# Moving two transpose evictions ahead on ScalarE at the handover from attention to feed-forward

## The chip, the cores and the metric

The kernel runs on one Trainium2 chip, as one program on all eight of its cores. Each core computes one of the eight sequences of the batch and exchanges nothing with the others. The metric is the device time in microseconds of the slowest core; lower is better.

## What is computed

```python
def reference(x, w_q, b_q, w_k, b_k, w_v, b_v, k_0, v_0, W, b, lora_down, lora_up, down_aux, up_aux):
    # x: (8, 2048, 1024)
    q = x @ w_q.T + b_q                       # 129 columns
    k = concat([k_0], x @ w_k.T + b_k)
    v = concat([v_0], x @ w_v.T + b_v)
    a = x + softmax(q @ k.T) @ v
    x1 = layernorm(x + a)                     # 2x + attention
    weff = W + up_aux @ (lora_up @ (lora_down @ down_aux))
    return layernorm(x1 + x1 @ weff.T + b)
```

## The kernel before

Each core works on 2048 rows of 1024 values, cut into 16 blocks of 128 rows. Every engine has one instruction stream written out by hand, and they meet through counting semaphores: `t` is raised by TensorE, `v` by VectorE, `sc` by ScalarE. A wait is a comparison of such a counter with a constant, and the constants (T_TP, VC_RL, SCC_O1 and so on) are computed at the top of the file from the order in which the engine raises them. Each engine's own stream is in order, so an instruction behind a wait starts only after it.

The stages are: projections of q and k, then v (line 318); row maxima of the scores (line 344); the transposed scores and their exponentials (375, ScalarE 624 to 628), which go into the large buffer AR, called PT there; attention times v (403 to 405), 16 blocks of 51 matmuls; and the feed-forward part, a dense product of the transposed x1 with the effective weight (461) and the second layernorm. The change is at the handover between the last two.

In the attention stage (the loop over j at line 387 on TensorE), block j accumulates into PO[j % 2] (halves of the PSUM tensor pq) and its row sums into PL[j % 2] (halves of pv0). VectorE takes the reciprocal of the row sum (line 557). ScalarE scales PO by it into o1s (line 634). VectorE adds 2x (561, 563), takes the statistics (566 to 569) and raises the counter that is called VC_Y. ScalarE takes the square root of the variance (637). VectorE takes its reciprocal and writes the normalised block into X1f (572 to 577), counter VC_R1. Behind block 15 VectorE clears the buffer Bb (581), casts product A (583) and product B (586), and then adds the loaded weight W to each of eight products of the low-rank path (591).

TensorE's order behind the last attention block is the list _TORDER at line 57. "tp" j is the transposition of the normalised block j (line 444, eight 128x128 float32 transposes into pv1 for even j, into pv0 for odd j). "A", "B" and "ct" c are the low-rank products that make the effective weight (412, 419, 428); "ffn" j is the feed-forward product of block j:

```python
_TORDER = ([("tp", 0), ("tp", 1), ("A", 0), ("tp", 2), ("B", 0), ("tp", 3)]
           + [x for c in range(ND) for x in [("ct", c), ("tp", c + 4)]]
           + [("tp", 12), ("tp", 13), ("ffn", 0), ("tp", 14), ("ffn", 1), ("tp", 15)]
           + [("ffn", j) for j in range(2, NT)])
```

A transposed block is evicted by ScalarE into AR, called X1T there (lines 642 for even j, 646 and 649 for odd j, in two halves). A transposition j waits for the eviction of j - 2, since they share PSUM; A waits for the scaling of block 14, "ct" 1 for that of block 15; B waits for VectorE's cast of A, "ct" 0 and 1 for its cast of B, and later ones for VectorE's weight adds.

ScalarE's order behind the exponentials is first the loop at line 631 (scaling and square root of each of the 16 attention blocks) and then the list _SORDER at line 94: the evictions of blocks 0 to 13, and then for each block the second layernorm ("ln"), with the evictions of 14 and 15 in between.

The SP queue loads the rows of x and then the eight blocks of W: the first two wait for the statistics (VC_Y) of blocks 14 and 15, the others for the weight add two before. The GpSimd queue loads the low-rank factors once the last transposed scores are done (line 237).

Of the kernel before, what the change touches and what calls it, by code (L numbers as in the profile page):

```python
# [15 lines left out]
NT = 16  # L16
# [24 lines left out]
T0C, V0C, SC0C = T0B + NT, V_PACKT, SC0B + NT  # L41
# [1 line left out]
VC_RL = lambda j: V0C + 3 * j + 1  # L43
VC_Y = lambda j: V0C + 3 * j + 2
VC_R1 = lambda j: V0C + 3 * j + 3
SCC_O1 = lambda j: SC0C + 2 * j + 1
SCC_SQ = lambda j: SC0C + 2 * j + 2
DX_X = lambda j: 16 * (j // 2 + 1)
DX_WT = lambda c: 128 + 16 * (c // 2 + 1)
DX_OUT = lambda j: 192 + 16 * (j // 2 + 1)  # L50
# [1 line left out]
T0D, V0D, SC0D, DG0D = T0C + NT, V0C + 3 * NT, SC0C + 2 * NT, DG_E2SPLIT  # L52
# [11 lines left out]
_cnt = T0D  # L64
# [23 lines left out]
_cnt = V0D + 10  # L88
# [2 lines left out]
    _cnt += 1; _V_R2[_j] = _cnt  # L91
V_Z = lambda j: _V_Z[j]
V_R2 = lambda j: _V_R2[j]
_SORDER = [("tp", j) for j in range(14)]
for _j in range(NT):
    _SORDER.append(("ln", _j))
    if _j + 14 < NT:
        _SORDER.append(("tp", _j + 14))
_SC_TP = [0] * NT
_SCD_SQ = [0] * NT  # L100
_SCD_OUT = [0] * NT
_cnt = SC0D
for _k, _j in _SORDER:
    if _k == "tp":
        _cnt += 1; _SC_TP[_j] = _cnt
    else:
        _cnt += 1; _SCD_SQ[_j] = _cnt
        _cnt += 1; _SCD_OUT[_j] = _cnt
SC_TP = lambda j: _SC_TP[j]
SCD_SQ = lambda j: _SCD_SQ[j]  # L110
SCD_OUT = lambda j: _SCD_OUT[j]
# [5 lines left out]
def build_nc(debug=False):  # L117
# [29 lines left out]
    with es:  # L147
# [68 lines left out]
        with nc.Block() as blk:  # L216
# [64 lines left out]
            def _(te):  # L281
# [105 lines left out]
                for j in range(NT):  # L387
                    if j >= 2:
                        te.wait_ge(sc, SCC_O1(j - 2))
                        te.wait_ge(v, VC_RL(j - 2))  # L390
# [17 lines left out]
                def emit_A():  # L408
                    te.wait_ge(dgp, DGP_ALL)
                    te.wait_ge(sc, SCC_O1(NT - 2))  # L410
                    for n in range(2):
# [11 lines left out]
                def emit_ct(c):  # L423
                    if c == 1:
                        te.wait_ge(sc, SCC_O1(NT - 1))
                    te.wait_ge(v, V_B if c < 2 else V_WEFF(c - 2))
# [6 lines left out]
                def emit_tp(j):  # L433
# [3 lines left out]
                    if j >= 2:  # L437
                        te.wait_ge(sc, SC_TP(j - 2))
                    for b in range(ND):
# [10 lines left out]
                def emit_ffn(j):  # L450
                    if j == 0:
                        te.wait_ge(dgp, DGP_ALL)
                    te.wait_ge(sc, SC_TP(j))
                    if j < 2:
# [58 lines left out]
            def _(ve):  # L513
# [40 lines left out]
                for j in range(NT):  # L554
# [3 lines left out]
                    ve.drain().then_inc(v, 1)  # L558
                    ve.wait_ge(sc, SCC_O1(j))
                    ve.wait_ge(dx[j % 2], DX_X(j))  # L560
# [9 lines left out]
                    ve.drain().then_inc(v, 1)  # L570
                    ve.wait_ge(sc, SCC_SQ(j))
                    ve.reciprocal(r1p[p], sigs[p])
# [24 lines left out]
            @blk.scalar  # L597
            def _(s):
                s.wait_ge(v, V_ONES)
                s.activation(o1s[0][:, 0:1], epsc, AF.Identity,  # L600
                             bias=epsc, scale=1.0)
                s.activation(o1s[1][:, 0:1], epsc, AF.Copy)
                s.activation(ys[0][:, 0:1], epsc, AF.Exp)
                s.activation(ys[1][:, 0:1], epsc, AF.Sqrt, bias=epsc, scale=1.0)
                s.wait_ge(t, T_QM)
                s.wait_ge(v, V_ONES)
                s.wait_ge(dsy, DSY_PRO)
                s.activation(QmT[:, :], pq[:, :], AF.Identity,
                             bias=bcols[:, 0:1], scale=1.0).then_inc(sc, 1)
                s.wait_ge(t, T_KM)  # L610
                s.activation(KmT[:, 0:1024], pv[0][:, :], AF.Identity,
                             bias=bcols[:, 1:2], scale=1.0)
                s.activation(KmT[:, 1024:2048], pv[1][:, :], AF.Identity,
                             bias=bcols[:, 1:2], scale=1.0).then_inc(sc, 1)
                s.wait_ge(t, T_E2)
                s.activation(Qe2[0:2, :], pq[0:2, :], AF.Identity,
                             bias=bcols[0:2, 2:3], scale=1.0).then_inc(sc, 1)
                s.wait_ge(v, V_PACK)
                s.activation(packf[:, 16:32], psd[:, :], AF.Exp).then_inc(sc, 1)  # L619

                for tt in range(NT):
                    s.wait_ge(t, TB(tt))
                    if tt % 2 == 0:
                        s.activation(PT[:, tt * S:(tt + 1) * S], pq[:, :],  # L624
                                     AF.Exp).then_inc(sc, 1)
                    else:
                        s.activation(PT[:, tt * S: tt * S + 1024], pv[0][:, :], AF.Exp)
                        s.activation(PT[:, tt * S + 1024:(tt + 1) * S], pv[1][:, :],
                                     AF.Exp).then_inc(sc, 1)

                for j in range(NT):
                    p = j % 2
                    s.wait_ge(v, VC_RL(j))
                    s.activation(o1s[p][:, :], PO[p][:, :], AF.Identity,  # L634
                                 scale=rls[p]).then_inc(sc, 1)
                    s.wait_ge(v, VC_Y(j))
                    s.activation(sigs[p], mvp[p][:, 1:2], AF.Sqrt,
                                 bias=epsc, scale=1.0).then_inc(sc, 1)
                def s_tp(j):
                    s.wait_ge(t, T_TP(j))  # L640
                    if j % 2 == 0:
                        s.activation(
                            bass.AP(PT, j * 128, [[NT * S, 128], [S, ND], [1, 128]]),
                            TP0[:, :], AF.Copy).then_inc(sc, 1)
                    else:
                        s.activation(
                            bass.AP(PT, j * 128, [[NT * S, 128], [S, 4], [1, 128]]),
                            PL[0][:, :], AF.Copy)
                        s.activation(
                            bass.AP(PT, 4 * S + j * 128,  # L650
                                    [[NT * S, 128], [S, 4], [1, 128]]),
                            PL[1][:, :], AF.Copy).then_inc(sc, 1)

                def s_ln(j):
                    p = j % 2
                    s.wait_ge(v, V_Z(j))
                    s.activation(sigs[p], mvp[p][:, 1:2], AF.Sqrt,
                                 bias=epsc, scale=1.0).then_inc(sc, 1)
                    s.wait_ge(v, V_R2(j))
                    if j >= 2:  # L660
                        s.wait_ge(dx[j % 2], DX_OUT(j - 2))
                    if j == NT - 1:
                        s.activation(o1s[p][:, 0:512], xs[p][:, 0:512], AF.Identity,
                                     bias=nmrp[p], scale=r1p[p]).then_inc(sc, 1)
                        s.activation(o1s[p][:, 512:1024], xs[p][:, 512:1024],
                                     AF.Identity,
                                     bias=nmrp[p], scale=r1p[p]).then_inc(sc, 1)
                    else:
                        s.activation(o1s[p][:, :], xs[p][:, :], AF.Identity,  # L669
                                     bias=nmrp[p], scale=r1p[p]).then_inc(sc, 1)  # L670

                for k, j in _SORDER:
                    (s_tp if k == "tp" else s_ln)(j)


    return nc
# [66 lines left out]
```

## Time and profile before

| what | us |
|---|---|
| median of the runs shown | 456.86 |
| lowest and highest of them | 456.41, 457.3 |
| the profiled execution | 457.81 |
| its span, first to last instruction, slowest core (core 1) | 456.0 |
| spans of the eight cores | 447.5 to 456.0 |

The profile is of one execution; its rows are of the slowest core, core 1, where nothing else is said. Times in the rows are microseconds from the start of that core's span. PE is TensorE's matmul side, PEld its weight loads, DVE VectorE, ACT ScalarE, SPq the SP engine's queue; a q behind an engine is its sequencer (a drain or a semaphore instruction). The granted clock is given as a share of 2.4 GHz: 0.5 is 1.2 GHz.

### The profile page before, as it was taken

Reading aid. Unit: us, or ns where it says so; the run is one execution under the profiler, and the core shown is the slowest. Engines: PE = TensorE matmul, PEld = TensorE weight load, DVE = VectorE, ACT = ScalarE, POOL = GpSimd, SP = SyncE. Lnnn points to the kernel's source line nnn. Section 1 sums busy time; section 2 is a strip of 40 time slices with the busy share of each in tenths; the row PEclk is TensorE's granted clock in tenths of the full one; section 3 lists DMA queues with packets and bytes.
Section 4 is the critical chain, followed back from the end, with each engine's and each line's share of the span. In section 5 each row is a group of like instructions: output and inputs, shape, how many; then the busy total and the mean of one; then the engine's idle time right before and its main releaser. Section 6 shows DMA issues by size and latency. Waiting matters only on the chain.

```text
span 456.0 us, 5172 instructions; the slowest of 8 cores (447.5 to 456.0 us)
## 1 busy us (share of the span) xinstructions
PE 378.4 (83%) x1893; PEld 165.1 (36%) x1893; DVE 195.3 (43%) x322; ACT 106.2 (23%) x126; POOL 18.2 (4%) x38
## 2 busy tenths in 40 slices
PE   0665899999978668879999999999977878989983
PEld 0222333333423223324444444444434544333431
DVE  7000033333399900002455455454454435576764
ACT  0203100000000038861221111211223252333332
POOL 8400000000000000010000000000000000000000
PEclk9979999999799979989999999999995599999998
DMA  7999200000000020023211212113112421223323
GB/s 123 161 159 165 45 0 0 1 0 1 0 1 1 0 93 1 0 34 84 92 47 54 86 47 83 56 48 92 47 49 74 153 94 46 93 102 130 126 105 139
DMA packets 10728, 30.06 MB, mean 66 GB/s; under 512 B 1744, under 2 KB 2896, under 8 KB 10704
## 3 DMA queue, kind: packets, MB, share of 16 engines
q1 hardware_dynamic: 6368, 21.57, 13.6%
q0 software_dynamic: 4336, 8.16, 11.4%
q8 instruction: 16, 0.26, 0.2%
q14 instruction: 8, 0.07, 0.0%
HBM read 28.95 MB, written 8.39 MB: 82 GB/s over the span
## 4 chain that ended last, share of the span: by engine, by line
issue 38%; PEld 27%; PEldq 10%; DVE 9%; DMA 8%; POOL 3%; ACT 2%; DVEq 2%; ACTq 0%; POOLq 0%
DMA Ke<-PTsink 8%; PEld pv L403 6%; PEld pq L404 5%; PEld pv L318 5%; PEld pq L461 4%; DVE mcols L533 3%; PEld pv L444 3%; DVE modd L536 2%; PEldq L381 2%; PEldq L470 2%; PEld pq L405 1%; PEldq L406 1%; DVE modd L537 1%; PEldq L431 1%; POOL AR L220 1%
## 5 line engine op out<-in xcount | busy, mean ns | idle before, releaser
L405 PE MATMUL pq<-Vh,AR 128*128 128x512 bf16 x256 | 98.1, 383 | 0.0
L404 PE MATMUL pq<-Vh,AR 128*128 128x512 bf16 x256 | 97.3, 380 | 0.0
L461 PE MATMUL pq<-Vh,AR 128*128 128x512 bf16 x256 | 60.4, 379 | 6.3 <-issue 5.7
L318 PE MATMUL pv<-AR 128*128 128x512 bf16 x256 | 57.8, 379 | 5.4 <-issue 3.5
L526 DVE TENSOR_TENSOR Vh<-pv,X1f 128x1024 bf16<-128x1024 f32 x16 | 19.6, 1226 | 84.2 <-PEq L322 84.2
L403 PE MATMUL pv<-Vh,AR 128*128 128x1 bf16 x256 | 42.2, 165 | 7.1 <-DVEq L558 4.8
L403 PEld LDWEIGHTS pv<-Vh,AR 128*128 128x128 bf16 x256 | 25.2, 98 | 43.9 <-issue 15.6
L461 PEld LDWEIGHTS pq<-Vh,AR 128*128 128x128 bf16 x256 | 23.8, 97 | 39.7 <-issue 13.5
L318 PEld LDWEIGHTS pv<-AR 128*128 128x128 bf16 x256 | 23.9, 97 | 39.4 <-issue 12.9
L404 PEld LDWEIGHTS pq<-Vh,AR 128*128 128x128 bf16 x256 | 24.7, 97 | 29.5 <-issue 1.0
L557 DVE RECIPROCAL smalls<-pv 128x1 f32<-128x1 f32 x16 | 2.7, 169 | 75.6 <-PEq L406 75.6
L634 ACT ACTIVATE o1s<-pq,smalls 128x1024 f32<-128x1024 f32 x16 | 17.8, 1114 | 63.0 <-DVEq L558 63.0
L444 PE MATMUL pv<-idf,X1f 128*128 128x128 f32 x128 | 22.2, 330 | 7.5 <-issue 3.3
L286 PE MATMUL pq<-AR 128*128 128x512 bf16 x32 | 10.2, 448 | 21.4 <-DMA AR<-xT 21.4
L619 ACT ACT_TABLE_LOAD x1 | 1.3, 1283 | 107.9 <-DVEq L550 107.9
L405 PEld LDWEIGHTS pq<-Vh,AR 128*128 128x128 bf16 x256 | 24.5, 96 | 0.0
L444 PEld LDWEIGHTS pv<-idf,X1f 128*128 128x128 f32 x128 | 17.9, 170 | 16.2 <-issue 16.2
L669 ACT ACTIVATE o1s<-xs,smalls 128x1024 f32<-128x1024 f32 x15 | 18.6, 1241 | 11.6 <-DVEq L510 11.6
L561 DVE SCALAR_TENSOR_TENSOR ys<-xs,o1s 128x512 f32<-128x512 f32 x16 | 11.1, 692 | 22.9 <-ACT o1s L634 22.9
L533 DVE TENSOR_REDUCE mcols<-pq 128x1 f32<-128x2048 f32 x8 | 18.3, 2282 | 3.8 <-PEq L348 3.8
L494 DVE TENSOR_TENSOR xs<-X1f,pq 128x512 f32<-128x512 f32 x15 | 10.3, 688 | 17.0 <-PEq L470 17.0
L624 ACT ACTIVATE AR<-pq 128x2048 bf16<-128x2048 f32 x8 | 15.0, 1878 | 7.4 <-PEq L381 7.4
(121 smaller groups left out, 423.8 us busy)
## 6 DMA issues: line engine op xcount, KB each, us to landing
xs<-x SPq DMA_DIRECT2D x16, 512.0 KB, 3.3
out<-o1s SPq DMA_DIRECT2D x15, 512.0 KB, 2.7
AR<-xT POOLq DMA_DIRECT2D x8, 512.0 KB, 19.4
xs<-WT SPq DMA_DIRECT2D x8, 512.0 KB, 3.3
AR<-wvT POOLq DMA_DIRECT2D x8, 256.0 KB, 32.3
AR<-wqkT POOLq DMA_DIRECT2D x8, 64.5 KB, 16.2
X1f<-bvb SPq DMA_DIRECT2D x1, 512.0 KB, 3.9
QmT<-lpack POOLq DMA_DIRECT2D x1, 512.0 KB, 6.3
```

What stands on the lines that cost most here:

```text
L318: ins = te.matmul(pv[tt % 2][:, n0:n1], XT[:, c * S + tt * 128: c * S + (tt + 1) * 128], wvb[:, c * D + n0: c * D + n1], start=(c == 0), s ...
L403: te.matmul(PL[j % 2][:, 0:1], lhs, r3_, start=first, stop=last)
L404: te.matmul(PO[j % 2][:, 0:512], lhs, r1_, start=first, stop=last)
L405: te.matmul(PO[j % 2][:, 512:1024], lhs, r2_, start=first, stop=last)
L444: te.matmul(outp, X1f[:, j * D + b * 128: j * D + (b + 1) * 128], idf[:, :], is_transpose=True, start=(b % 4 == 0), stop=(b % 4 == 3))
L461: te.matmul(FO[j % 2][:, n0:n1], X1T[:, c * S + j * 128: c * S + (j + 1) * 128], WeffT[:, c * D + n0: c * D + n1], start=(c == 0), stop=False)
L526: ve.tensor_tensor(Vh[:, tt * VW: tt * VW + D], pv[tt % 2][:, :], bvbs[:, :], OP.add).then_inc(v, 1)
L533: ve.reduce_max(mcols[:, j:j + 1], pq[:, :], axis=AX).then_inc(v, 1)
L561: ve.scalar_tensor_tensor(ys[p][:, 0:512], xs[p][:, 0:512], 2.0, o1s[p][:, 0:512], OP.mult, OP.add)
L624: s.activation(PT[:, tt * S:(tt + 1) * S], pq[:, :], AF.Exp).then_inc(sc, 1)
L634: s.activation(o1s[p][:, :], PO[p][:, :], AF.Identity, scale=rls[p]).then_inc(sc, 1)
L669: s.activation(o1s[p][:, :], xs[p][:, :], AF.Identity, bias=nmrp[p], scale=r1p[p]).then_inc(sc, 1)
```

## The change

ScalarE's loop over the 16 attention blocks is split into two helpers, one for the scaling ("o1") and one for the square root ("sq"), and the list _SORDER now covers them too. For blocks 0 to 14 the order is as before. At the end the order before was: scaling 15, square root 15, eviction 0, eviction 1, eviction 2. It becomes: eviction 0, scaling 15, eviction 1, square root 15, eviction 2. The counts that other engines wait for are computed from the new list. Nothing else is changed.

```diff
@@ -43,8 +43,6 @@
-SCC_O1 = lambda j: SC0C + 2 * j + 1
-SCC_SQ = lambda j: SC0C + 2 * j + 2
@@ -91,21 +89,33 @@
-_SORDER = [("tp", j) for j in range(14)]
+_SORDER = []
+for _j in range(NT - 1):
+    _SORDER += [("o1", _j), ("sq", _j)]
+_SORDER += [("tp", 0), ("o1", NT - 1), ("tp", 1), ("sq", NT - 1)]
+_SORDER += [("tp", _j) for _j in range(2, 14)]
 for _j in range(NT):
     _SORDER.append(("ln", _j))
     if _j + 14 < NT:
         _SORDER.append(("tp", _j + 14))
...
-_cnt = SC0D
+_cnt = SC0C
 for _k, _j in _SORDER:
-    if _k == "tp":
+    if _k == "o1":
+        _cnt += 1; _SC_O1[_j] = _cnt
+    elif _k == "sq":
+        _cnt += 1; _SC_SQ[_j] = _cnt
+    elif _k == "tp":
         _cnt += 1; _SC_TP[_j] = _cnt
...
@@ -628,11 +638,13 @@
-                for j in range(NT):
+                def s_o1(j):
                     p = j % 2
                     s.wait_ge(v, VC_RL(j))
                     s.activation(o1s[p][:, :], PO[p][:, :], AF.Identity,
                                  scale=rls[p]).then_inc(sc, 1)
+                def s_sq(j):
+                    p = j % 2
                     s.wait_ge(v, VC_Y(j))
                     s.activation(sigs[p], mvp[p][:, 1:2], AF.Sqrt,
                                  bias=epsc, scale=1.0).then_inc(sc, 1)
@@ -669,8 +681,9 @@
+                sdisp = {"o1": s_o1, "sq": s_sq, "tp": s_tp, "ln": s_ln}
                 for k, j in _SORDER:
-                    (s_tp if k == "tp" else s_ln)(j)
+                    sdisp[k](j)
```

## Rows read from the trace of the kernel before

**Rows 1.** The page: busy time by engine, and the strip of granted clock.

```profile
PE 378.4 (83%) x1893; PEld 165.1 (36%) x1893; DVE 195.3 (43%) x322; ACT 106.2 (23%) x126; POOL 18.2 (4%) x38
...
PEclk9979999999799979989999999999995599999998
```

**Rows 2.** The list of cores: span and mean granted clock.

```profile
core 0: 447.5 us, clock 0.974
core 1: 456.0 us, clock 0.946
```

**Rows 3.** The chain of waits, core 1, handover: start, duration, step.

```profile
336.41 1.12 ACT o1s L634
...
340.76 0.30 ACT smalls L637
...
342.82 2.14 DVEq L584
345.21 0.91 PEldq L421
```

**Rows 4.** The timeline of core 1, handover: start, duration, instruction, [idle before, releaser].

```profile
336.11 0.17 DVE L557 RECIPROCAL smalls<-pv 128x1 f32<-128x1 f32 x1 [1.93 <-PEq L406]
...
336.22 1.06 PE L444 MATMUL pv<-idf,X1f 128*128 128x128 f32 x8 [0.23 <-issue]
...
337.66 1.06 PE L444 MATMUL pv<-idf,X1f 128*128 128x128 f32 x8 [0.38 <-issue]
...
339.06 0.59 PE L412 MATMUL pq<-QmT,KmT 100*4 100x512 bf16 x2 [0.34 <-issue]
...
340.74 0.33 SPq L263 DMA_DIRECT2D xs<-WT  x1
...
340.97 1.00 ACT L642 ACTIVATE AR<-pv 128x1024 bf16<-128x1024 f32 x1
...
341.87 0.59 ACT L646 ACTIVATE AR<-pv 128x512 bf16<-128x512 f32 x1
...
342.12 1.84 PE L444 MATMUL pv<-idf,X1f 128*128 128x128 f32 x8 [2.47 <-ACT AR L642]
...
343.77 1.15 DVE L583 CAST Vh<-pq 4x1024 bf16<-4x1024 f32 x1
344.07 1.02 ACT L642 ACTIVATE AR<-pv 128x1024 bf16<-128x1024 f32 x1 [1.13 <-PEq L448]
...
345.09 1.02 PE L419 MATMUL pq<-Vh,KmT 4*50 4x512 bf16 x2 [1.13 <-DVEq L584]
...
346.44 1.94 PE L444 MATMUL pv<-idf,X1f 128*128 128x128 f32 x8 [0.33 <-issue]
```

**Rows 5.** The timeline of core 1, later: three weight products and the first feed-forward product.

```profile
359.29 1.01 PE L428 MATMUL pq<-QmT,Vh 128*128 128x512 bf16 x2 [0.23 <-issue]
...
362.81 0.59 PE L428 MATMUL pq<-QmT,Vh 128*128 128x512 bf16 x2 [0.23 <-issue]
...
365.03 0.59 PE L428 MATMUL pq<-QmT,Vh 128*128 128x512 bf16 x2 [0.23 <-DVEq L593]
...
374.79 1.46 PE L461 MATMUL pq<-Vh,AR 128*128 128x512 bf16 x6 [0.44 <-issue]
```

**Rows 6.** The timeline of core 0: reciprocal, product B, block 4, feed-forward start.

```profile
332.05 0.17 DVE L557 RECIPROCAL smalls<-pv 128x1 f32<-128x1 f32 x1 [1.93 <-PEq L406]
...
341.03 1.01 PE L419 MATMUL pq<-Vh,KmT 4*50 4x512 bf16 x2 [1.77 <-DVEq L584]
...
345.90 1.06 PE L444 MATMUL pv<-idf,X1f 128*128 128x128 f32 x8 [0.34 <-ACT AR L649]
...
366.16 1.89 PE L461 MATMUL pq<-Vh,AR 128*128 128x512 bf16 x7 [0.44 <-issue]
```

**Rows 7.** Windows, core 1: busy us (instructions) by engine, granted clock, DMA.

```profile
345.10:362.60 17.50, 14.75 (x50) 8.50 (x50) 6.12 (x5) 4.22 (x6) 0.00 (x0) 0.50 0.29 90
```

**Rows 8.** VectorE's weight adds (line 591), core 1: idle time before them, by releaser.

```profile
  PEq L431: 12.2, 6
```

More of the change, by code:

```diff
@@ L98 @@
         _SORDER.append(("tp", _j + 14))
+_SC_O1 = [0] * NT
+_SC_SQ = [0] * NT
 _SC_TP = [0] * NT
@@ L108 @@
         _cnt += 1; _SCD_OUT[_j] = _cnt
+SCC_O1 = lambda j: _SC_O1[j]
+SCC_SQ = lambda j: _SC_SQ[j]
 SC_TP = lambda j: _SC_TP[j]
```

## The prediction, made before the changed kernel was run

> **What bounds the kernel now.** I read the page first. TensorE is busy for 83% of the span, ScalarE for 23% [rows 1]: a change in ScalarE's order can pay or cost only where ScalarE sits in TensorE's way. The strip of granted clock in the same rows has one deep dip, two slices of 11.4 us at 0.5 (342 to 365 us). So the place of the change, the handover from attention to the feed-forward part, is also the one long place where TensorE runs at 1.2 instead of 2.4 GHz. Then the list of cores: spans go from 447.5 to 456.0 us, and the slowest, core 1, also has the lowest mean clock [rows 2]. Last the chain of waits and the timeline of core 1 around 336 us, to see what the handover waits for.
>
> The chain [rows 3] leaves TensorE at the last attention block (336.4) and does not come back until 345.21. In between it is: ScalarE's scaling of block 15 (line 634, 1.12), VectorE's residual add (561), its statistics, ScalarE's square root (637), VectorE's normalisation, the memset of Bb and the cast of A (up to the step released by line 584), then TensorE's product B (419). TensorE does other things meanwhile, but B, the cast of B and the first weight product (428) need this chain. The timeline [rows 4] shows the same from TensorE's side: transposes of block 0 at 336.22, block 1 at 337.66, product A at 339.06, a hole of 2.47 us that ends with ScalarE's eviction of block 0, transposes of block 2 at 342.12, a hole of 1.13, B at 345.09.
>
> **The change, part by part.** Two evictions of transposes move ahead on ScalarE: block 0's goes in front of the scaling of block 15, block 1's in front of the square root of block 15. For blocks 0 to 14 the order and every wait are as before, so nothing up to 336.1 moves. The renumbered counts add no wait: each consumer waits for the same result.
>
> (a) Block 2's transposes. They wait for block 0's eviction, before at 340.97 + 1.00. Block 0's transposes end at 336.22 + 1.06 = 337.28; an eviction starts 0.11 after its transposes (342.12 + 1.84 = 343.96, eviction at 344.07) [rows 4], so now it runs from 337.39 to 338.41. TensorE then goes from A (ends 339.06 + 0.59 = 339.65) straight on: with the usual gap of about 0.34, block 2 starts at 339.99, 2.13 us earlier. That removes the hole the eye falls on. It is worth nothing: the next instruction on TensorE is B, which waits for VectorE's cast of A (343.77 + 1.15 = 344.92), not for block 2 (343.96). There is 0.96 us of slack there already, and moving block 2 forward only widens it.
>
> (b) The scaling of block 15. It started at 336.41, when its reciprocal (336.11) was ready. Now ScalarE is already standing at the wait for block 0's transposes, and its queue is in order. The scaling starts when that eviction is over: 337.39 + 1.02, less the 0.10 by which neighbours on ScalarE overlap (340.97 + 1.00 = 341.97, next start 341.87) = 338.30, that is 1.89 later. The wait for block 0's transposes (0.98 of it) and the eviction (0.91) are both on the chain. Nothing hides them: the residual add of block 15 is the next thing VectorE does, and everything VectorE does up to B's cast stands behind it in order. The term is +1.89.
>
> (c) The square root of block 15. Block 1's eviction comes in front. Its transposes end at 337.66 + 1.06 = 338.72, so it starts behind the scaling at 338.30 + 1.12 - 0.10 = 339.32 and its two halves of 0.59 end near 340.4. The statistics of block 15 are now ready at 340.76 + 1.89 = 342.65. Its cover is VectorE's work between scaling and root, 340.76 - 336.41 - 1.12 = 3.23 us [rows 3]; cost 0. Without that cover it would be the 1.2 us of the two halves [rows 4].
>
> (d) What is queued behind. ScalarE's eviction of block 2 stands behind the root, near 342.9; its reader is the transposes of block 4, before at 349.96 and now later. Block 3's transposes need block 1's eviction (340.4) and stand behind B at 346.98. Both cost 0. On the SP queue the load of weight block 1 waits for the statistics of block 15 (issued at 340.74, now 342.63) and every later load waits for a VectorE add that moves with the chain; block 0's load waits for block 14 and stays. No load gets nearer to its reader. The GpSimd queue has issued all its loads after the last exponentials.
>
> So B starts at 345.09 + 1.89 = 346.98 on core 1. On core 0 B also starts 8.98 us after the last reciprocal (341.03 - 332.05 against 345.09 - 336.11) [rows 4, 6], so I take it that all eight cores pay the term. From B on TensorE is in its own order (B, block 3, weight product, block 4, ...), one pass after the other with gaps of 0.2 to 0.35 us, so the chain arrives whole at the first feed-forward product (374.79 [rows 5]), and behind it TensorE is dense: no later slack gives it back.
>
> (e) The clock. B, block 3 and the pairs behind them ran at 1.2 GHz on core 1: granted clock 0.50 from 345.1 to 362.6 us [rows 7]. A pair (weight product and transposes) takes 362.81 - 359.29 = 3.52 us at the low clock and 365.03 - 362.81 = 2.22 at the high one [rows 5]: 1.3 us for each pair that is run low. On core 0 the clock was back for block 4 at 345.90 (1.06 us), 13.85 us after its reciprocal at 332.05; on core 1 only about 26.6 after (362.7 - 336.11). The feed-forward part began 34.11 after the reciprocal on core 0 and 38.68 on core 1 [rows 4 to 6]. The instructions were the same, so the moment of the rise isn't fixed by them alone: the change moves all of them by 1.89 and each core is dealt anew. Does the change tend to one side? Before, TensorE had block 2's transposes between A and B, and was never without work for more than 2.47 us. After it, block 2 ends near 341.05 and B comes at 346.98: 5.9 us with nothing at all. I see nothing in it that could bring the clock back sooner, and the dense attention work ends no later than before, so I don't expect the fall to be avoided. Bounds: at best the slowest core gets core 0's stretch, 38.68 - 34.11 = -4.6; at worst it is low up to the feed-forward part, three more pairs (3.9), the product of the fourth (0.4, two matmuls of 512 columns at half the clock) and three lone transpose blocks (3 x 0.88, from 1.94 against 1.06 [rows 4]), +7.0. I take one and a half more pairs, +2.0, because eight cores draw and the slowest counts, and because the silence before B is longer; nearer to the present stretch than to either end.
>
> The Trainium skill (TensorE: Matmul & The Clock Gate, Part 4: PE-mode transpose) says that transposes don't count as TensorE work for the raising of the clock. By that, moving block 2 would change nothing in the clock's eyes and the sum would be (b) alone; core 0's low clock did end behind one transposed block and one product, which neither bears this out nor denies it.
>
> **The sum.** 1.89 + 2.0 = 3.9 us on the slowest core. The profiled execution took 457.81 us, 1.81 more than its span of 456.0; that makes 461.7. It stood 0.95 above the median 456.86 of the runs shown, so the forecast for a median is 456.86 + 3.9 = 460.8 us.
>
> **The rivals.**
> 1. The chain alone: the clock's stretch stays as long as it is, shifted. For it: pairs after B keep their spacing. Against: each core has its own length already. 456.86 + 1.89 = 458.8.
> 2. The other side, faster than before: the slowest core's clock comes back as early as core 0's, at the first weight product behind B. The place is the stretch from B on, the price -4.6, and it decides from the point at which more than 1.89 / 1.3 = 1.5 fewer pairs run low on the slowest of the cores. 456.86 + 1.89 - 4.6 = 454.2. For it: core 0 [rows 6]. Against: all the slow cores must draw well together, after a longer silence.
> 3. The low clock lasts to the feed-forward part on at least one of the long cores: 456.86 + 1.89 + 7.0 = 465.8, and more if the first products there are still low. For it: core 1 had only three and a half pairs left to go.
> 4. The change does not do what it says: block 0's eviction is off the chain because something later than B is the real bound, such as the weight loads. On core 1 six of the eight weight adds wait for TensorE rather than a load, which speaks against it [rows 8]. 456.9.
>
> **How the numbers follow.** Forecast (1.89 plus up to three more low pairs, 459.3 to 463.5): 0.60. Chain alone: 0.18. Rival 2: 0.09. Rival 3: 0.10. No effect: 0.03. The range 457.5 to 465.0 holds the forecast and rival 1 and leaves rival 2, rival 4 and most of rival 3 out, about two in ten. A measurement of this kernel tells about 2%, 9.1 us, from no change: faster means under 447.7, which none of the cases reaches (0.01); slower means over 466.0, the upper half of rival 3 (0.06); the same has 0.93.
>
> **What would show it.** In the changed profile: ScalarE's line for even evictions (642 of before) runs once ahead of the last scaling, about 1.2 us after the last reciprocal, and the scaling starts 2.2 us after that reciprocal instead of 0.30. Block 2's transposes follow A without the 2.47 us hole. B starts 10.9 us after the reciprocal instead of 8.98, on every core. The chain of waits has the eviction and TensorE's transposes of block 0 in front of the scaling. If B starts at 9 us, (b) is wrong; if it starts at 10.9 and the time is below 457.5 or above 463.5, (e) is: then the granted clock after B on the slowest core shows how many pairs were run low.

## The result, and the profile after

The changed kernel takes 462.46 us (median; 461.51 to 465.71), the kernel before 456.4 in the runs made beside it (454.44 to 458.71). The ratio is 1.0141, 95% interval 1.0113 to 1.0169: slower by 1.4%, some 6 us, clear of noise and short of 2%. The forecast was 460.8, with a range of 457.5 to 465.0. In some executions of these kernels the cores of one die show a lower granted clock than the others and run longer: the ratios leave such executions out, and of the profiled execution of e6 only cores 0 to 3 are read, since cores 4 to 7 were in that state.

The page of the changed kernel, strip of granted clock (one slice is 11.5 us):

```profile
PEclk9997999999899979999999999999975569999997
```

Against the strip in [rows 1], the dip now has a 7, two 5 and a 6 instead of two 5. The list of cores:

```profile
core 1: 461.1 us, clock 0.936
core 2: 459.4 us, clock 0.936
...
core 6: 460.4 us, clock 0.936
core 7: 451.3 us, clock 0.963
```

Before, core 1 alone stood near the end [rows 2]; now three cores do, all at the same mean clock. The chain of waits of the changed kernel, core 1, handover (start, duration, step):

```profile
333.69 0.99 PEldq L458
334.80 0.88 issue
335.68 1.12 ACT o1s L644
...
340.03 0.30 ACT smalls L649
...
342.08 2.14 DVEq L594
344.48 0.91 PEldq L431
```

It is the chain of [rows 3] with a new head: TensorE's transposes of block 0 (the drain at line 458) and 0.88 of issue, in which ScalarE's eviction runs, stand in front of the scaling. From the scaling to B (product B of the low-rank path) it has the same steps and lengths. The timeline of the same stretch (start, duration, instruction, [idle before, releaser]):

```profile
333.47 0.17 DVE L567 RECIPROCAL smalls<-pv 128x1 f32<-128x1 f32 x1 [1.93 <-PEq L416]
...
334.76 1.02 ACT L654 ACTIVATE AR<-pv 128x1024 bf16<-128x1024 f32 x1 [4.66 <-PEq L458]
...
335.68 1.11 ACT L644 ACTIVATE o1s<-pq,smalls 128x1024 f32<-128x1024 f32 x1
...
336.42 0.59 PE L422 MATMUL pq<-QmT,KmT 100*4 100x512 bf16 x2 [0.34 <-issue]
...
337.34 1.06 PE L454 MATMUL pv<-idf,X1f 128*128 128x128 f32 x8 [0.33 <-issue]
...
344.36 1.01 PE L429 MATMUL pq<-Vh,KmT 4*50 4x512 bf16 x2 [5.95 <-DVEq L594]
```

The scaling starts 2.21 us after the reciprocal (before 0.30), block 2's transposes 3.87 after it (before 6.01, [rows 4]), and B 10.89 after it (before 8.98). The two idle stretches of TensorE, 2.47 and 1.13, have become one of 5.95. Then two windows of core 1 (the stretch and its length; busy us and instructions of PE, PEld, DVE, ACT and POOL; granted clock; busy share of the DMA engines; GB/s):

```profile
338.50:344.30 5.80, 0.00 (x0) 0.00 (x0) 4.50 (x8) 1.21 (x2) 0.00 (x0) 0.65 0.28 90
344.30:377.00 32.70, 27.24 (x94) 16.06 (x95) 11.02 (x9) 9.34 (x14) 0.00 (x0) 0.50 0.30 97
```

The lines themselves tell the clock: a block of transposes takes 1.06 us at 2.4 GHz and 1.94 at 1.2, B or a weight product 0.59 and 1.01. From B on TensorE runs at 1.2 GHz for 33 us, up to the threshold of the feed-forward part; in [rows 7] that ended after 17.5. That is where the rest of the loss stands; e3 and e4 below test it. It is not so on every core. On core 0 of the same execution B stands at the same place, and the clock is back for block 4 (timeline):

```profile
345.12 1.01 PE L429 MATMUL pq<-Vh,KmT 4*50 4x512 bf16 x2 [5.96 <-DVEq L594]
...
349.98 1.06 PE L454 MATMUL pv<-idf,X1f 128*128 128x128 f32 x8 [0.33 <-ACT AR L661]
```

For all experiments I read the same two lengths on every core: from the last reciprocal to B, and to the first feed-forward product (the last reciprocal of the row sum, and the first product of the line that is 461 before, in each core's timeline). The second I call the handover. "Shortest, mean, longest" are over the eight cores of the profiled execution (of e6 over cores 0 to 3); the ratios are to the kernel before, with 95% intervals. The kernel before was run again beside each group of experiments, with medians of 455.69 (e1 to e4), 455.7 (e5 to e8), 454.8 (e9 to e11) and 455.93 (e12), so across groups the ratios say more than the medians.

| kernel | median us | ratio (interval) | B after | handover: shortest, mean, longest |
|---|---|---|---|---|
| before | 456.4 | 1 | 8.98 | 34.1, 36.1, 38.7 |
| the change | 462.46 | 1.0141 (1.0113 to 1.0169) | 10.89 | 36.3, 41.1, 46.6 |
| e1 eviction 0 behind the scaling | 457.13 | 1.0013 (0.998 to 1.0046) | 8.97 | 33.9, 35.7, 38.7 |
| e2 first half only | 461.65 | 1.0132 (1.0089 to 1.0175) | 10.88 | 37.1, 41.3, 46.5 |
| e3 the change, filled | 453.96 | 0.9946 (0.9917 to 0.9974) | 10.88 | 34.1, 34.2, 34.9 |
| e4 before, filled | 452.38 | 0.9934 (0.9897 to 0.9971) | 8.97 | 32.2, 33.0, 35.4 |
| e5 delay only | 462.25 | 1.0168 (1.0084 to 1.0251) | 10.44 | 36.4, 42.3, 46.2 |
| e6 memset early | 459.95 | 1.0106 (1.0003 to 1.0208) | 7.96 to 8.17 | 33.1, 39.1, 43.5 |
| e7 low-rank path early | 448.8 | 0.9891 (0.9808 to 0.9974) | 0.11 | 28.6, 29.9, 32.9 |
| e8 e7 with the change's order | 450.14 | 0.9905 (0.9859 to 0.995) | 0.11 | 29.6, 31.2, 35.0 |
| e9 long delay | 458.35 | 1.0073 (1.004 to 1.0107) | 12.33 | 37.4, 38.6, 39.7 |
| e10 e7 with six weight buffers | 447.1 | 0.9843 (0.9803 to 0.9883) | 0.11 | 27.3, 27.4, 27.7 |
| e11 the change, half filled | 463.95 | 1.0223 (1.0179 to 1.0267) | 10.89 | 45.3, 46.0, 46.8 |
| e12 e6, filled | 451.11 | 0.9895 (0.9823 to 0.9968) | 8.03 | 31.2, 31.7, 32.6 |

### The profile page after: what moved, and what is told of

It is laid out like the page before. It is cut to its first block, busy times and chain, and to the rows that moved or that the text cites. A ratio compares the mean times of both kernels' runs of the same rounds, so it can differ in the third digit from the quotient of the medians.

```text
span 461.1 us, 5172 instructions; the slowest of 8 cores (451.3 to 461.1 us)
## 1 busy us (share of the span) xinstructions
PE 381.3 (83%) x1893; PEld 167.5 (36%) x1893; DVE 195.2 (42%) x322; ACT 106.2 (23%) x126; POOL 18.2 (4%) x38
## 4 chain that ended last, share of the span: by engine, by line
issue 38%; PEld 29%; PEldq 10%; DVE 9%; DMA 7%; ACT 3%; POOL 2%; DVEq 2%; ACTq 0%; POOLq 0%
DMA AR<-xT 6%; PEld pv L413 6%; PEld pq L414 5%; PEld pv L328 5%; PEld pq L471 4%; DVE mcols L543 4%; PEld pv L454 4%; DVE modd L546 2%; PEldq L391 2%; PEldq L441 2%; PEldq L480 2%; PEld pq L415 1%; DVE modd L547 1%; POOL AR L230 1%; POOL AR L232 1%
## 5 line engine op out<-in xcount | busy, mean ns | idle before, releaser
L471 PEld LDWEIGHTS pq<-Vh,AR 128*128 128x128 bf16 x256 | 23.8, 97 | 39.7 <-issue 13.5
L454 PE MATMUL pv<-idf,X1f 128*128 128x128 f32 x128 | 25.6, 367 | 5.4 <-issue 4.0
L454 PEld LDWEIGHTS pv<-idf,X1f 128*128 128x128 f32 x128 | 20.8, 192 | 15.9 <-issue 15.9
L681 ACT ACTIVATE o1s<-xs,smalls 128x1024 f32<-128x1024 f32 x15 | 18.6, 1241 | 11.5 <-DVEq L520 11.5
L601 DVE TENSOR_TENSOR Vh<-pq,xs 128x1024 bf16<-128x1024 f32 x8 | 9.8, 1225 | 18.6 <-PEq L441 18.6
```

The source lines that it names most:

```text
L454: te.matmul(outp, X1f[:, j * D + b * 128: j * D + (b + 1) * 128], idf[:, :], is_transpose=True, start=(b % 4 == 0), stop=(b % 4 == 3))
L471: te.matmul(FO[j % 2][:, n0:n1], X1T[:, c * S + j * 128: c * S + (j + 1) * 128], WeffT[:, c * D + n0: c * D + n1], start=(c == 0), stop=False)
L681: s.activation(o1s[p][:, :], xs[p][:, :], AF.Identity, bias=nmrp[p], scale=r1p[p]).then_inc(sc, 1)
```

## The experiments

**Which half of the change costs (e1, e2).** In e1 eviction 0 stands behind the scaling, eviction 1 stays in front of the square root:

```diff
-_SORDER += [("tp", 0), ("o1", NT - 1), ("tp", 1), ("sq", NT - 1)]
+_SORDER += [("o1", NT - 1), ("tp", 0), ("tp", 1), ("sq", NT - 1)]
```

> The eviction of block 0 stands behind the scaling of block 15 (order: scaling 15, eviction 0, eviction 1, square root 15). Theory (the price is the eviction in front of the scaling): product B starts 8.98 us after the last reciprocal, as before, though block 2's transposes still start about 3.9 us after it; time 456.4, within 1.5 us of before. Rival (early transposes of block 2 and the longer silence in front of B cost clock by themselves): B at 8.98 but a longer low clock, 458 to 461.

457.13, ratio 1.0013: as before. B is back at 8.97, although block 2's transposes still run early and TensorE is idle for 4 us in one piece in front of B (e1, core 0, timeline):

```profile
337.41 1.06 PE L454 MATMUL pv<-idf,X1f 128*128 128x128 f32 x8 [0.33 <-ACT AR L661]
...
342.50 1.00 PE L429 MATMUL pq<-Vh,KmT 4*50 4x512 bf16 x2 [4.03 <-DVEq L594]
```

So bringing block 2's transposes forward by 2.1 us is worth nothing, as step (a) had it, and neither they nor a silence of 4 us (a stretch in which TensorE does nothing) cost anything that the interval shows, which runs from -0.9 to 2.1 us. e2 is the other half alone:

```diff
-_SORDER += [("tp", 0), ("o1", NT - 1), ("tp", 1), ("sq", NT - 1)]
+_SORDER += [("tp", 0), ("o1", NT - 1), ("sq", NT - 1), ("tp", 1)]
```

> Only the first half of the change: eviction 0 in front of the scaling, eviction 1 behind the square root as before. Theory: all of the cost is here, B 10.9 us after the reciprocal, time as the changed kernel, 462.5 within 1.5. Rival (eviction 1 in front of the square root takes part): below 461.

461.65, an interval that covers the change's, with the change's handover. The whole loss comes from eviction 0 in front of the scaling; eviction 1 in front of the root is free, as step (c) had it.

**Chain and clock apart (e3, e4).** Dense matmuls, whose results are overwritten, keep TensorE busy up to B: 24 behind block 2 in the changed kernel; 9 behind A and 7 behind block 2 in the kernel before.

```diff
+                def fill(k):
+                    te.wait_ge(sc, SCC_O1(NT - 1))
+                    for i in range(k):
+                        te.matmul(FO[1][:, (i % 2) * 512:(i % 2 + 1) * 512],
+                                  Vh[:, 0:128], Vh[:, 1025:1537],
+                                  start=True, stop=True)
...
                     emitters[k](j)
+                    if (k, j) == ('tp', 2):
+                        fill(24)
```

> The changed kernel with 24 dense matmuls of 512 columns on TensorE between block 2's transposes and product B (their results are overwritten, the output is the same), some 5.2 of the 5.9 us silence. Theory (chain 1.89 plus low clock): B still at 10.9 us, but the clock stays at 2.4 GHz up to the feed-forward part, so the time falls to about 453, 1.9 above the filled kernel before. Rival (the clock is not what costs, the chain or the loads are): no change, 462.

> The kernel before with 9 dense matmuls in the hole behind product A and 7 in the hole behind block 2's transposes, so that TensorE is busy up to B. Theory: B at 8.98, clock at 2.4 GHz throughout the handover, the feed-forward part starts about 33 us after the reciprocal on all cores, time about 451. The difference from the filled changed kernel is the chain alone, 1.9. Rival (clock does not cost): 456.4, and the difference from the changed kernel stays 6.

The filled change takes 453.96, faster than the kernel before. Core 4 of it, timeline and window:

```profile
341.61 5.14 PE L485 MATMUL pq<-Vh 128*128 128x512 bf16 x23 [0.45 <-issue]
...
347.11 0.59 PE L429 MATMUL pq<-Vh,KmT 4*50 4x512 bf16 x2 [0.36 <-DVEq L603]
```

```profile
345.00:360.00 15.00, 11.00 (x66) 6.26 (x65) 8.05 (x7) 5.30 (x8) 0.00 (x0) 1.00 0.38 125
```

B is as late as in the change and 0.59 us instead of 1.01, and the clock stays at 2.4 GHz; no weight product is run low (at 1.2 GHz) on any core. By the ratios, work whose results nobody reads takes some 9 us off the changed kernel (1.0141 to 0.9946) and 3 off the one before (1 to 0.9934). In the filled kernel before, one core missed what was expected. Core 6 waits 2.02 us for a weight add that waits for its load (timeline), and there the clock falls; its handover is the 35.4 of the table:

```profile
359.17 1.01 PE L428 MATMUL pq<-QmT,Vh 128*128 128x512 bf16 x2 [2.02 <-DVEq L604]
```

What remains between the two filled kernels is the chain: the medians over the cores of the handover are 34.17 and 32.47, 1.7 apart (the means, with that core, 1.3), and the median times differ by 1.6, though their ratios alone, 0.9946 and 0.9934, would not tell them apart. So the loss of about 6 us is 1.9 of chain, by the move of B, and about 4 of clock.

**Why the low clock is longer: silence, or the place of B (e5, e9, e11, e6).** The changed kernel has both a longer unbroken silence and a later B. In e5 ScalarE's order is that of before, but two activations with unused results delay the scaling:

```diff
+_SORDER += [("dl", 0), ("o1", NT - 1), ("sq", NT - 1), ("tp", 0), ("tp", 1)]
...
+                def s_dl(j):
+                    s.wait_ge(v, VC_RL(NT - 1))
+                    s.activation(Ke2[:, 0:1024], X1f[:, 0:D], AF.Identity)
+                    s.activation(Ke2[:, 1024:1536], X1f[:, 0:512], AF.Identity)
```

> ScalarE's order as before, but two extra activations of 1024 and 512 elements (about 1.85 us, results unused) in front of the scaling of block 15. The chain is as late as in the change, B at about 10.8 us after the reciprocal, while block 2's transposes keep their old place behind eviction 0, so that TensorE's silence in front of B is about 1.9 us and the one before it 4.2. Theory A (the later place of B and the pairs behind it lengthens the low clock): as the changed kernel, 462. Theory B (the long unbroken silence in front of B lengthens it): the chain alone, about 458.5.

They took 1.45 us rather than 1.85 (B at 10.44), and the time is 462.25, on the side of theory A: three cores ran low up to the feed-forward part, with block 2's transposes in their old place between two shorter silences, 3.9 and 1.0 us. (The first is longer than the 2.47 of before, but e1 has one of 4.0 and loses nothing.) e9 goes further the same way and delays by four activations; its edit against e5:

```diff
                     s.activation(Ke2[:, 0:1024], X1f[:, 0:D], AF.Identity)
-                    s.activation(Ke2[:, 1024:1536], X1f[:, 0:512], AF.Identity)
+                    s.activation(Ke2[:, 1024:2048], X1f[:, 0:D], AF.Identity)
+                    s.activation(PTsink[:, 0:1024], X1f[:, 0:D], AF.Identity)
+                    s.activation(PTsink[:, 1024:1536], X1f[:, 0:512], AF.Identity)
```

> As the delay-only kernel, but with four extra activations, about 3.4 us in front of the scaling of block 15, so B starts at about 12.4 us after the reciprocal, later than in the change. Theory A (what counts is where B and the pairs behind it fall, not how late they are; a place so far off can be as good as the old one): the low stretch is short again, the time is chain only, 3.4 above before, 458 to 460, below the changed kernel although its chain is 1.5 us longer. Theory B (later or more silence is worse): 464 to 468.

458.35, ratio 1.0073: B is 1.4 us later than in the change, and the kernel is 3 to 4 us faster than the change (4.1 by the medians, 3.1 by the ratios, 1.0073 against 1.0141, whose intervals don't touch). Its timeline and a window, core 7, the slowest:

```profile
338.00 0.17 DVE L569 RECIPROCAL smalls<-pv 128x1 f32<-128x1 f32 x1 [1.93 <-PEq L418]
...
347.35 1.94 PE L456 MATMUL pv<-idf,X1f 128*128 128x128 f32 x8 [5.85 <-ACT AR L656]
...
350.33 1.01 PE L431 MATMUL pq<-Vh,KmT 4*50 4x512 bf16 x2 [1.04 <-DVEq L596]
```

```profile
358.00:375.00 17.00, 12.91 (x75) 8.01 (x74) 8.34 (x7) 7.36 (x12) 0.00 (x0) 0.92 0.54 181
```

It has a silence of 5.85 us too (in front of block 2's transposes, where the change has it in front of B), and B is run low, but the clock is low for only a small part of the window from 358 us on, and no core ran more than two weight products low. Its handover is the one of before plus 2.5 on average, with half the spread (2.3 us against 4.6). So neither a long silence nor lateness as such makes the low stretch long. A silence of that length directly in front of B, with a short low stretch behind it, is shown by single cores only, such as core 0 of the change. e11 is the change with 12 matmuls of filling instead of 24; its edit against e3:

```diff
-                        fill(24)
+                        fill(12)
```

> The changed kernel with 12 dense matmuls behind block 2's transposes instead of 24, about 2.6 us of the 5.9 us silence, so 3.3 us remain in front of B. If it is the silence that brings the clock down, a half dose leaves the fall on some cores and takes it from others: 455 to 461 by the slowest core. If any dense work there is enough: 454.

463.95, worse than no filling, against both expectations. Its timeline and window, core 4:

```profile
340.51 2.54 PE L485 MATMUL pq<-Vh 128*128 128x512 bf16 x11 [0.45 <-issue]
...
346.05 0.59 PE L429 MATMUL pq<-Vh,KmT 4*50 4x512 bf16 x2 [3.00 <-DVEq L603]
...
346.98 1.07 PE L454 MATMUL pv<-idf,X1f 128*128 128x128 f32 x8 [0.34 <-issue]
...
348.31 1.01 PE L438 MATMUL pq<-QmT,Vh 128*128 128x512 bf16 x2 [0.27 <-DVEq L606]
```

```profile
360.00:375.00 15.00, 12.26 (x42) 7.30 (x43) 5.49 (x5) 4.22 (x6) 0.00 (x0) 0.50 0.39 134
```

On this core B and block 3's transposes still run at 2.4 GHz; the fall comes at the first weight product, behind them, with a silence of 3.0 us before B. On cores 1, 6 and 7 it comes within block 3's transposes (1.11 to 1.37 us) or right behind them. On cores 0, 2, 3 and 5 B itself is already low, behind the same silence (core 0, timeline):

```profile
341.92 1.01 PE L429 MATMUL pq<-Vh,KmT 4*50 4x512 bf16 x2 [3.00 <-DVEq L603]
```

Either way the low clock then lasts to the feed-forward part, on all eight cores. So half the filling put the fall later on four cores and shortened it on none; why it lasts to the end on every core isn't shown.

e6 moves B the other way, by placing a memset into idle time of VectorE:

```diff
                     ve.drain().then_inc(v, 1)
+                    if j == NT - 1:
+                        ve.memset(Bb, 0.0)
                     ve.wait_ge(sc, SCC_O1(j))
...
-                ve.wait_ge(t, TC(NT - 1))
-                ve.memset(Bb, 0.0)
```

> The kernel before with the memset of Bb moved into VectorE's wait for the scaling of block 15 (its 0.91 us fit into 1.41 us of idle time), so B starts about 1.25 us earlier, at 7.7 after the reciprocal. Chain term: 455.2. If the length of the low clock goes by the place of B, it may change by some pairs as well, either way: 450 to 460; if it does not, 454.5 to 456.

The chain is shorter by 0.8 to 1.0 us, and the kernel is slower: 459.95, ratio 1.0106 (the interval just excludes 1). The handovers of cores 0 to 3 are 40.5, 43.5, 39.4 and 33.1. Three are longer than any of the kernel before. With filling (9 behind A, 3 behind block 2) the same kernel behaves as its chain says:

> The kernel with the early memset of Bb (which took 460 although its chain is about 0.9 us shorter), with 9 dense matmuls behind product A and 3 behind block 2's transposes. Theory: its loss was low clock alone; kept at 2.4 GHz it is the filled kernel before less 0.9, so 451 to 452, and no weight product is run low. Rival (the memset's place itself costs): 455 or more.

451.11, all cores at a handover of 31.2 to 32.6. So an edit that shortens the chain by 0.9 us lost some 5 us by its ratio as it stood (a wide interval, 0.1 to 9.5 us), and with the clock held it stands 1.3 us below the filled kernel before (452.38; the intervals overlap). The early memset itself costs nothing that shows.

**The low-rank path off the handover (e7, e8, e10).** If B is what all waits for, B should not be there. In e7 product A is computed inside attention block 15 (its inputs are loaded long before), B right behind that block, ScalarE's order is that of e1, and the casts go to Ke2, which is no longer read:

```diff
-Ab = Vh[0:4, 13376:14400]
-Bb = Vh[:, 14400:15424]
+Ab = Ke2[0:4, 0:1024]
+Bb = Ke2[:, 1024:2048]
...
-_TORDER = ([("tp", 0), ("tp", 1), ("A", 0), ("tp", 2), ("B", 0), ("tp", 3)]
-           + [x for c in range(ND) for x in [("ct", c), ("tp", c + 4)]]
+_TORDER = ([("B", 0), ("tp", 0), ("tp", 1), ("ct", 0), ("tp", 2), ("ct", 1),
+            ("tp", 3), ("tp", 4)]
+           + [x for c in range(2, ND) for x in [("ct", c), ("tp", c + 3)]]
+           + [("tp", 11)]
...
+                    if j == NT - 1:
+                        ve.wait_ge(t, T_B)
+                        ve.tensor_copy(Bb[0:50, :], FO[0][0:50, :])
+                        ve.drain().then_inc(v, 1)
                     ve.wait_ge(sc, SCC_O1(j))
```

> Products A and B taken off the handover: A is computed inside attention block 15, B right behind it, their casts go to the free buffer Ke2 and stand ahead of block 15's residual add on VectorE; ScalarE's order is scaling 15, eviction 0, eviction 1, square root 15; weight products start before the transposes of block 3. B starts about 0.1 us after the reciprocal and the feed-forward part begins 22 to 27 us after it instead of 34 to 39. Expected 442 to 448, with a low clock that is short or absent. If the chain of the handover were not the bound (the weight loads are), the gain would be under 5 us: above 451.

448.8, ratio 0.9891: some 5 us faster by the ratio (interval 1.2 to 8.8). The fall right behind the attention blocks is gone on all cores (core 0, windows):

```profile
334.00:340.00 6.00, 4.64 (x31) 2.84 (x30) 4.17 (x7) 3.23 (x4) 0.00 (x0) 1.00 0.00 0
...
352.00:358.00 6.00, 3.52 (x20) 1.80 (x19) 2.45 (x2) 1.97 (x3) 0.00 (x0) 0.88 0.51 169
358.00:364.00 6.00, 4.91 (x21) 4.02 (x21) 2.45 (x2) 2.25 (x4) 0.00 (x0) 0.50 0.27 89
```

The gain is a little short of what I expected: the handover is 28.6 to 32.9 rather than 22 to 27. On every core four to seven of the eight weight adds now wait for their load, and on cores 0 and 5 the clock falls there (idle time of line 604 by releaser, core 0: total, times):

```profile
  DMA xs<-WT: 7.7, 5
```

e8 puts the change's order on top of it:

```diff
-_SORDER += [("o1", NT - 1), ("tp", 0), ("tp", 1), ("sq", NT - 1)]
+_SORDER += [("tp", 0), ("o1", NT - 1), ("tp", 1), ("sq", NT - 1)]
```

> The same kernel with the change's order on ScalarE (eviction 0 in front of the scaling of block 15). The residual add of block 15, its statistics and with them the load of weight block 1 and the first weight add come later by about 2 us. Theory: 1.5 to 2.5 us above the kernel with the low-rank path early. Rival (the order costs only where B stands behind the scaling, and that is gone): same time within 0.7.

450.14 against 448.8, and a mean handover 1.4 longer; the ratios are only 0.6 us apart and their intervals overlap. The order may cost here too, by somewhat less than expected, but the runs don't decide between the theory (1.5 to 2.5) and the rival (within 0.7).

e10 is e7 with six buffers for the weight loads; the first six loads then wait for early steps of VectorE in blocks 14 and 15 instead of weight adds:

```diff
-        WTs = xs
+        WTs = [xs[0], o1s[0], ys[0], xs[1], o1s[1], ys[1], xs[0], o1s[0]]
```

> The kernel with the low-rank path early, and the eight weight blocks loaded into six buffers (the two xs, and the o1s and ys tiles that lie idle in the handover) so that the loads of blocks 1 to 5 don't wait for weight adds. In the kernel without it six or so of the eight weight adds wait for a load, and the feed-forward part starts about 29 us after the reciprocal on most cores, with a low clock late in the pairs on some. If those loads bind: the feed-forward part starts 21 to 24 us after it, time 442 to 445. If the bandwidth shared by the cores binds instead: 447 to 449.

447.1, ratio 0.9843, the best kernel of the study, 1.6% ahead of the kernel before. No core ran a weight product low, and all handovers are within 0.4 us. By its time it falls into the range that I had given to a shared bandwidth as the bound (447 to 449), but the traces speak against that: on all eight cores six of the eight weight adds wait for TensorE, and none for a load. So loads did bind in e7, and my 21 to 24 us were too low, since TensorE's own work binds now. Core 5, timeline:

```profile
358.97 1.23 DVE L601 TENSOR_TENSOR Vh<-pq,o1s 128x1024 bf16<-128x1024 f32 x1 [1.00 <-PEq L439]
...
360.51 1.06 PE L452 MATMUL pv<-idf,X1f 128*128 128x128 f32 x8 [0.34 <-DVEq L603]
...
361.90 1.06 PE L452 MATMUL pv<-idf,X1f 128*128 128x128 f32 x8 [0.33 <-issue]
```

The last weight add (358.97) waits for TensorE. A block of transposes takes 1.39 us start to start and a weight product some 0.83 more (2.22 - 1.39, from the pair in [rows 5]): 14 blocks and 8 products are 26.1 us of the 27.3.

## Why the prediction was right or wrong

Step (a) held: block 2's transposes started 3.87 us after the reciprocal (forecast 339.99 - 336.11 = 3.88), the 2.47 us hole went, and e1 shows that it was worth nothing.

Step (b) held: the scaling came 1.91 later (forecast 1.89) and B at 10.88 to 10.89 on every core (10.87); e2 shows that it is this move alone that costs, the filled pair puts the chain at about 1.7.

Steps (c) and (d) held: e1 has eviction 1 in front of the root too and loses nothing, and on core 1 of the changed kernel all eight weight adds wait for TensorE (18.6 us), none for a load.

Step (e) had the right sign and was sized too small. I took +2.0 for one and a half more low pairs on the slowest core. The measured total less the chain is 6.1 - 1.9 = 4.2 us, twice that, and on core 1 all eight weight products were low instead of four. The mean handover over the cores grew by 5.0, of which 3.1 are clock. On cores 1, 2 and 6 the clock stayed low up to the last transposes in front of the feed-forward part, which was rival 3, and core 1's handover grew by 46.49 - 38.68 - 1.91 = 5.9 beyond the chain, where I had priced 7.0. The time did not reach rival 3's 465.8, because core 1 came to the handover 2.6 us earlier this time (reciprocal at 333.47 against 336.11). I had given rival 3 a chance of 0.10; in the profiled executions of the change, of e2 and of e5 it happened on two or three cores of eight. So the number came out inside the forecast's band while what happened was rival 3, and that the two go together is luck: in the profiled execution an earlier start of the handover on core 1 made up for part of a low stretch that I had thought unlikely.

The reason I gave for that sign, the longer silence in front of B, isn't borne out. The low stretch lengthens without it, in e5 with the silence cut in two and in e6 with none longer than the 2.5 us of before; and in e9 it is short behind a silence as long, though that one stands a block earlier. What the runs do show is that its length is out of step with lateness: the kernels with B at about 8.0, 10.4 and 10.9 us have longer stretches on average than those with B at 9.0 and 12.3. They don't show that B's place is the cause. It can't be all of it, for with B at 10.88 to 10.89 on every core of the change the handovers go from 36.3 to 46.6. The other half of my argument, that moving every step deals each core anew, fits that, though no run tests it. Rival 1 (the chain alone) is what the filled kernels show and what e9 comes near; rival 2 did not happen; rival 4 is excluded by e1 and e2, in which the loss goes and comes with eviction 0.

On the rule that I weighed, that transposes don't count for raising the clock (the Trainium skill, TensorE: Matmul & The Clock Gate, Part 4: PE-mode transpose), this trace disagrees. The changed kernel, core 1, timeline just ahead of the feed-forward part:

```profile
372.70 1.01 PE L438 MATMUL pq<-QmT,Vh 128*128 128x512 bf16 x2 [0.23 <-issue]
...
374.05 1.94 PE L454 MATMUL pv<-idf,X1f 128*128 128x128 f32 x8 [0.34 <-issue]
...
376.32 1.80 PE L454 MATMUL pv<-idf,X1f 128*128 128x128 f32 x8 [0.33 <-issue]
...
378.45 1.07 PE L454 MATMUL pv<-idf,X1f 128*128 128x128 f32 x8 [0.34 <-issue]
```

The last product ends at 373.71. Behind it there are only transposes, 1.94, then 1.80, then 1.07: the clock rose near the end of the second block, some 4 us after the last matmul that isn't a transpose. Here the clock had stayed low for 33 us while weight products stood between the transposes, and it rose in a stretch of float32 transposes alone.

Open: what lets the clock rise early on one core and late on another, and how the placing of the pairs bears on it. I varied the place of B at five values and the filling, and did not test the pairs' own spacing or their share of transposes.

## What to carry to other kernels

Before hoisting work on an in-order engine to close the gap that a consumer shows, ask what that consumer waits for next: here the gap closed and the next wait simply took it over, while the hoisted eviction, and the wait in front of it, delayed the head of the chain that mattered. Where a stretch of short, dependent steps runs at the low TensorE clock, an edit's effect isn't its critical-path arithmetic: edits of -0.9, +1.5, +1.9 and +3.4 us on the chain gave about +5, +8, +6 and +3 us by their ratios. (The first two have wide intervals, 0.1 to 9.5 and 3.8 to 11.4 us.) Test such edits once with the array kept busy by throwaway matmuls over the whole gap, which gives the chain its price with the clock held. Better, move the serial path under dense work: that removed some 5 us here, and 7 with the loads given more buffers.

## What I had not expected of the hardware

A low clock can be stable through busy work: on core 1 of the changed kernel TensorE was busy for 27.24 of 32.7 us at 1.2 GHz and stayed there, while on core 0 the same instructions in the same order brought it back within 5 us of B. Sixteen matmuls of filling in otherwise idle time made the kernel before faster by 0.7% (interval 0.3 to 1.0%), without any change to its useful work. And a half dose was worse than none: with 12 instead of 24 in the changed kernel, all eight cores were low up to the last transposes of the handover, with a ratio of 1.0223 against 1.0141 without filling and 0.9946 with 24.
